# Layer norms of a graph network: statistics per tile, normalisation per group of tiles

### Which function is being tuned?

```python
def _L2_gnn_ref(...):
    ...
    update = _gelu(combined @ uW1 + ub1) @ uW2 + ub2
    h = x + update
    mu = jnp.mean(h, axis=-1, keepdims=True)
    var = jnp.mean(jnp.square(h - mu), axis=-1, keepdims=True)
    return (h - mu) * jax.lax.rsqrt(var + 1e-05) * ln_g + ln_b
...
    h = jnp.maximum(_layernorm(x, axis=-1), 0.0)
    x = x + _L0_gnn_ref(h, edge_index, ...)
    h = jnp.maximum(_layernorm(x, axis=-1), 0.0)
    x = x + _L1_gnn_ref(h, edge_index, ...)          # two graph convolutions, numbers 3 and 4
    h = jnp.maximum(_layernorm(x, axis=-1), 0.0)
    x = x + _L2_gnn_ref(h, edge_index, ...)          # the gated edge layer
    h = jnp.maximum(_layernorm(x, axis=-1), 0.0)
    x = x + _L3_gnn_ref(h, ..., src, dst)            # attention over edges, four heads
    return x
```

### What was edited?

The sum, mean and variance passes are replaced by one bn_stats for each tile, which gives count, mean and spread of the even and of the odd features; a few operations on 128x49 join them for all tiles. In the dense stage before the second norm, and in the dense stage before the third layer's inner norm, these bn_stats follow each group's eviction; at the third norm they follow each tile of convolution 4. Subtraction and scaling are done by group: two groups before a dense stage, and group g+2 after the eviction of group g. TensorE waits for each group. For convolution 3 the ReLU moves into ScalarE's copy of the transposed tiles. In the inner norm ScalarE subtracts and scales tile by tile, and VectorE applies the gain, adds to X and takes the statistics for the fourth norm, group by group.

```diff
-            def dense(h_in, ws):
+            def dense(h_in, ws, by_group=False):
 
                 w_0, cols = WEIGHTS.index(ws[0]), len(ws) * D
                 w_all = W[:, w_0:w_0 + len(ws), :].rearrange("p n f -> p (n f)")
-                at["stage"] += 1
-                pe.wait_ge(nodes_ready, at["stage"])
+                before = at["stage"]
+                at["stage"] += GROUPS if by_group else 1
+                if not by_group:
+                    pe.wait_ge(nodes_ready, at["stage"])
 
                 def turn(g):
                     k = at["turn"] + g
+                    if by_group:
+                        pe.wait_ge(nodes_ready, before + g + 1)
...
             def dense_heads(h_in):
 
-                at["stage"] += 1
-                assert at["stage"] == FAST_STAGES
-                pe.wait_ge(nodes_ready, at["stage"])
+                assert at["stage"] + 1 == FAST_STAGES
                 pe.wait_ge(weights_landed, 16)
 
                 def turn(g):
                     k = at["turn"] + g
+                    pe.wait_ge(nodes_ready, FAST_STAGES + g)
                     wait(pe, hT_ready, k - 1)
...
-            def dense(n_w=1, cast=False):
+            def dense(n_w=1, cast=False, of=ACT.Copy):
...
-                    act.activation(hT[:, k % 2, 0:cols], p_tr[k % 2][0:D, 0:cols], ACT.Copy).then_inc(hT_ready, 1)
+                    act.activation(hT[:, k % 2, 0:cols], p_tr[k % 2][0:D, 0:cols], of).then_inc(hT_ready, 1)
...
+            def scale_nodes():
+
+                at["root"] += 1
+                act.wait_ge(stats_wanted, at["root"])
+                for g in range(GROUPS):
+                    for t in tiles_of(g):
+                        op = act.activation(H[:, t, :], V[:, t, :], ACT.Identity, bias=st[:, 4, t:t + 1],
+                                            scale=st[:, 2, t:t + 1])
+                        if t == 0:
+                            op.then_inc(stats_ready, 1)
+                    op.then_inc(scaled_ready, 1)
...
-                dense(cast=fast)
+                dense(cast=fast, of=ACT.Relu)
...
+                scale_nodes()
...
+            def measure(of, one):
+
+                dve.bn_stats(out=spread[:, one, :].rearrange("p o k -> p (o k)"),
+                             in_=of[:, one, :].rearrange("p o f -> p (o f)"))
+
+            def measure_group(of, g):
+                dve.drain()
+                for t in tiles_of(g):
+                    measure(of, slice(t, t + 1))
+
+            def invert_spreads():
+
+                evens, odds = spread[:, :, 1], spread[:, :, 4]
+                dve.drain()
+                dve.tensor_tensor(st[:, 3, :], evens, odds, ALU.add)
+                dve.tensor_tensor(st[:, 2, :], evens, odds, ALU.subtract)
+                dve.tensor_tensor(st[:, 0, :], spread[:, :, 2], spread[:, :, 5], ALU.add)
+                dve.drain()
+                dve.tensor_scalar(st[:, 3, :], st[:, 3, :], 0.5, None, ALU.mult)
+                dve.tensor_tensor(st[:, 2, :], st[:, 2, :], st[:, 2, :], ALU.mult)
+                dve.drain()
+                dve.scalar_tensor_tensor(out=st[:, 0, :], in0=st[:, 2, :], scalar=D / 4.0, in1=st[:, 0, :], op0=ALU.mult,
+                                         op1=ALU.add)
+                dve.drain()
+                rsqrt(1e-5, 1.0 / D)
+
+            def centre_tiles(g):
+
+                for t in tiles_of(g):
+                    op = dve.tensor_scalar(H[:, t, :], X[:, t, :], st[:, 3, t:t + 1], st[:, 2, t:t + 1], ALU.subtract,
+                                           ALU.mult)
+                op.then_inc(nodes_ready, 1)
+
+            def norm_group(g):
+
+                group = slice(GRP * g, GRP * g + len(tiles_of(g)))
+
+                def pair(k):
+                    return st[:, k, group].unsqueeze(2).to_broadcast([P, len(tiles_of(g)), D])
+                dve.tensor_tensor(H[:, group, :], X[:, group, :], pair(3), ALU.subtract)
+                dve.drain()
+                dve.scalar_tensor_tensor(out=H[:, group, :], in0=H[:, group, :], scalar=0.0, in1=pair(2), op0=ALU.max,
+                                         op1=ALU.mult).then_inc(nodes_ready, 1)
 
...
             def dense(tos, ready=False, biases=None, factor=None, base=None, table=False,
-                      split=None, listed=False):
+                      split=None, listed=False, ahead=None, behind=None):
 
 
 
                 if ready:
                     dve.sem_inc(nodes_ready, 1)
+                if ahead:
+                    ahead(0)
+                    ahead(1)
                 for g in range(GROUPS):
                     for tiles_in in bank_tiles(g, len(tos)):
                         dve.wait_ge(product, at["mm"] + 1)
@@ -1764,6 +1803,10 @@
                         split_group(g - 1, split)
                     if listed and 0 <= g - LISTS_FROM < SETS:
                         prepare_lists(g - LISTS_FROM)
+                    if ahead and g + 2 < GROUPS:
+                        ahead(g + 2)
+                    if behind:
+                        behind(g)
                 if split is not None:
                     split_group(GROUPS - 1, split)
                 dve.drain()
@@ -1961,6 +2004,8 @@
 
             def dense_heads():
 
...
             def dense_heads():
 
+                norm_group(0)
+                norm_group(1)
                 dve.wait_ge(values_cleared, 3)
                 for g in range(GROUPS):
                     n_t = len(tiles_of(g))
@@ -1972,6 +2017,9 @@
                                     p_mm[at["mm"] % 2][:, 0:n_t * D].rearrange("p (t e f) -> p t e f", t=n_t, e=HEADS)
                                     ).then_inc(product_used, 1)
                     at["mm"] += 1
+                    if g + 2 < GROUPS:
+                        norm_group(g + 2)
+                dve.drain()
 
             def finish_heads(b):
 
...
-                dense([X], base=X)
-
-                norm(H, X, T, relu=True)
+                dense([X], base=X, behind=lambda g: measure_group(X, g))
+                invert_spreads()
 
                 def prelu(of, tmp):
 
@@ -2056,22 +2103,23 @@
                     dve.drain()
                     dve.scalar_tensor_tensor(out=H[:, of, :], in0=AGG[:, of, 0:D], scalar=0.0, in1=tmp[:, of, :],
                                              op0=ALU.max, op1=ALU.add)
-                convolution(3, "L1_gnn_b1", prelu)
+                convolution(3, "L1_gnn_b1", prelu, ahead=centre_tiles)
                 dve.drain()
                 dve.sem_inc(nodes_ready, 1)
 
                 def to_x(of, tmp):
                     dve.tensor_tensor(X[:, of, :], X[:, of, :], AGG[:, of, 0:D], ALU.add)
                     dve.drain()
-                    moments(H, X, tmp, of)
+                    for one in [of] if fast else [slice(t, t + 1) for t in range(TILES)]:
+                        measure(X, one)
                 convolution(4, "L1_gnn_b2", to_x)
 
                 if fast:
                     dve.sem_inc(nodes_settled, 1)
-                norm(H, X, T, relu=True, centred=True)
+                invert_spreads()
                 if fast:
                     dve.memset(R[:, :, :, :], 0.0)
-                dense([T, V], biases=["L2_gnn_mb1", "L2_gnn_gb1"], table=True)
+                dense([T, V], biases=["L2_gnn_mb1", "L2_gnn_gb1"], table=True, ahead=norm_group)
 
                 dve.wait_ge(table_stored, 16 * GROUPS * (2 if fast else CONVS + 2))
                 dense([T], ready=True, biases=["L2_gnn_ub1"])
@@ -2093,20 +2141,27 @@
                 dense([T], ready=True, base=T)
                 dve.sem_inc(gelu_wanted, 1)
                 dve.wait_ge(gelu_nodes, 1)
-                dense([V], ready=True, base=H)
-                norm(H, V, T)
-                dve.tensor_tensor(H[:, :, :], H[:, :, :], per_feature("L2_gnn_ln_g"), ALU.mult)
-                dve.drain()
-                add_to_x(H[:, :, :])
-
-                norm(H, X, T, relu=True)
+                dense([V], ready=True, base=H, behind=lambda g: measure_group(V, g))
+                invert_spreads()
+                at["root"] += 1
+                dve.scalar_tensor_tensor(out=st[:, 4, :], in0=st[:, 3, :], scalar=-1.0, in1=st[:, 2, :], op0=ALU.mult,
+                                         op1=ALU.mult).then_inc(stats_wanted, 1)
+                for g in range(GROUPS):
+                    group = slice(GRP * g, GRP * g + len(tiles_of(g)))
+                    dve.wait_ge(scaled_ready, g + 1)
+                    dve.tensor_tensor(H[:, group, :], H[:, group, :], B[:, bias_index("L2_gnn_ln_g"), :].unsqueeze(1)
+                                      .to_broadcast([P, len(tiles_of(g)), D]), ALU.mult)
+                    dve.drain()
+                    dve.tensor_tensor(X[:, group, :], X[:, group, :], H[:, group, :], ALU.add)
+                    measure_group(X, g)
+                invert_spreads()
                 if fast:
                     dense_heads()
```

(47 more changed lines are left out.)

### What did one profiled run look like?

How to read it: one execution, slowest core, us unless ns; L and a number is a source line. 1 busy time by engine, 2 the same in 40 slices (tenths; PEclk the granted TensorE clock), 3 DMA queues, 4 the chain that set the end, 5 groups by cost and what they waited for, 6 DMA issues and landing times.

```text
span 5948.3 us, 95155 instructions
## 1 busy us (share of the span) xinstructions
PE 4881.9 (82%) x32966; PEld 2872.2 (48%) x32966; DVE 3746.2 (63%) x6197; ACT 2502.4 (42%) x4261; POOL 2868.5 (48%) x3038
## 2 busy tenths in 40 slices
PE   5888899997999966666666666665599999999999
PEld 3777777786777743333333333333433333333334
DVE  7999723225244455555555555554589999999996
ACT  5777400001000033333333333331267777777775
POOL 3100000000000077777777777775067777777775
PEclk9999999998999987777777877776699999999997
DMA  2333486884868644444444444442011121111210
GB/s 65 141 151 154 169 268 210 267 252 137 269 207 268 205 122 131 136 130 133 134 130 137 131 130 137 130 132 69 7 50 52 53 59 52 52 52 52 58 53 20
DMA packets 296193, 759.01 MB, mean 128 GB/s; under 512 B 81000, under 2 KB 183464, under 8 KB 289704
## 3 DMA queue, kind: packets, MB, share of 16 engines
q1 hardware_dynamic: 217352, 595.36, 31.1%
q0 software_dynamic: 78624, 160.79, 10.1%
HBM read 589.77 MB, written 166.22 MB: 127 GB/s over the span
## 4 chain that ended last, share of the span: by engine, by line
PE 50%; POOL 26%; DVE 11%; issue 10%; DVEq 2%; ACT 1%; DMA 1%; SPq 0%; POOLq 0%
POOL GA L716 25%; PE p_e L1012 20%; PE p_e L1137 12%; PE p_tr L1150 10%; PE p_mm L1121 3%; PE p_mm L977 1%; DVE VA L1621 1%; DVE GA L1621 1%; DVE R L1621 1%; DVE GA L1623 1%; POOL VA L716 1%; PE p_tr L964 1%; DVE M L1621 1%; DVEq L1785 1%; PE p_tr L922 1%
## 5 line engine op out<-in xcount | busy, mean ns | idle before, releaser
L716 POOL DMA_INDIRECT GA<-table_mg,VA x1568 | 1492.0, 952 | 1926.8 <-DMA table_mg<-VA 1423.9
L2000 DVE TENSOR_TENSOR VA<-VA,p_mm 128x1024 f32<-128x1024 f32 (+1 forms) x1274 | 1418.5, 1156 | 159.1 <-POOL VA L815 144.9
L815 POOL TENSOR_SCALAR VA<-VA 128x1024 f32<-128x1024 f32 (+1 forms) x1274 | 1241.5, 993 | 492.2 <-ACT VA L1394 487.8
L1050 PE MATMUL p_e<-GA,C 128*128 128x384 f32 x896 | 558.8, 798 | 693.4 <-DMA GA<-table_mg,VA 693.4
L1394 ACT ACTIVATE VA<-p_e 128x1024 f32<-128x1024 f32 (+1 forms) x637 | 621.6, 976 | 378.2 <-PE p_e L1137 378.1
L1050 PEld LDWEIGHTS p_e<-GA,C 128*128 128x128 f32 x896 | 270.8, 317 | 957.1 <-DMA GA<-table_mg,VA 761.7
L1150 PE MATMUL p_tr<-VA,GA 128*32 128x512 f32 (+1 forms) x5096 | 659.0, 591 | 0.1
L1820 DVE TENSOR_TENSOR M<-GA,p_mm 128x1344 f32<-128x1344 f32 x112 | 174.1, 1554 | 744.1 <-ACT GA L1343 744.0
L1343 ACT ACTIVATE GA<-p_e 128x384 f32<-128x384 f32 x448 | 220.0, 491 | 998.5 <-PE p_e L1050 998.5
L1012 PE MATMUL p_e<-GA,VA 128*128 128x288 bf16 x4802 | 609.4, 287 | 11.2 <-DVEq L1769 11.2
L1012 PE MATMUL p_e<-GA 128*128 128x288 bf16 x4802 | 608.2, 287 | 10.8 <-DVEq L1769 10.8
(11 more groups left out here) (221 smaller groups left out, 7501.1 us busy)
## 6 DMA issues: line engine op xcount, KB each, us to landing
GA<-adj SPq DMA_DIRECT2D x98, 800.0 KB, 4.7
VA<-adj SPq DMA_DIRECT2D x98, 800.0 KB, 4.7
run_m<-R SPq DMA_DIRECT2D x112, 700.0 KB, 3.8
GA<-adj SPq DMA_DIRECT2D x98, 768.0 KB, 4.6
VA<-adj SPq DMA_DIRECT2D x98, 768.0 KB, 4.5
H<-adj SPq DMA_DIRECT2D x56, 896.0 KB, 5.2
adj<-GA SPq DMA_DIRECT2D x25, 1568.0 KB, 5.2
adj<-VA SPq DMA_DIRECT2D x24, 1568.0 KB, 5.2
```

The lines of the kernel that those rows point to most:

```text
L716: pool.indirect_dma_start(out=to, out_offset=None, in_=of, in_offset=bass.IndirectOffsetOnAxis(ap=at, axis=0)).then_inc(s, 16)
L815: pool.tensor_scalar(e, e, HIGH, LOW, ALU.min, ALU.max).then_inc(clipped, 1)
L1050: pe.matmul(p_h[k][0:CH, 0:4 * D].rearrange("p (a f) -> p a f", a=2), C[0:CH, C_ID:C_ID + CH], G[0:CH, h, 2 * k:2 * k + 2, 0:2 * D], start ...
L2000: dve.tensor_tensor(e, e, p_mm[n % 2][:, 0:across(b)].unsqueeze(1).to_broadcast([P, 2, across(b)]), ALU.mult).then_inc(weighed, 1)
```

### How fast was the old version?

| what | before |
|---|---|
| time, median of 3 runs | 5940.47 us (5939.35 to 5940.93) |
| profiled execution, its own time | 5950.08 us |
| span of the profile | 5948.3 us |
| granted TensorE clock, mean | 0.898 |
| busy share: PE, PEld, DVE, ACT, POOL | 82%, 48%, 63%, 42%, 48% |
| chain that ended last, by engine | PE 50%, POOL 26%, DVE 11%, issue 10% |

### Did it help?

The kernel now needs 0.85% more time.

The changed kernel takes 5990.3 us (median of 8 runs, 5980.54 to 6006.43); the kernel before, over 10 runs, 5939.9 us. The ratio is 1.0085, 95% interval 1.007 to 1.010: 50 us slower. The profiled execution took 6006.0 us, with a span of 6004.1 us and a mean clock of 0.882 (0.898 before). The eight runs lie in two clusters, four at 5,981 us and four at 5,999 to 6,006, so the median falls between them where no run lies; the profiled execution belongs to the upper one.

What follows compares the result with a forecast made beforehand. The prediction took VectorE to bound the kernel where the change acts. Removed 22 + 4 + 31 = 57 us, added about 30 + 28 + 21 = 79, net 22 us slower: 5,962 us, range 5,942 to 5,986.

Steps and rivals of the forecast that it cites:

- What the change removes: Whole-array norm passes while TensorE idles: 22 us less at the second norm, 4 at the third, 31 before the heads' stage.
- The ring: In eleven groups of three dense stages, eviction, normalisation, transposes and products follow one another: about 79 us added.
- the clock in the ring: TensorE's granted clock in the three stages: convolution 3's round 4.5 us at full, 5.8 at half; third layer's 3.9 or 5.7.
- The sum: Time added in the three dense stages: about 30 us in convolution 3's, 28 in the third layer's, 21 in the heads'.
- The way to the other side: VectorE's own load alone paces the three stages, which grow some 7 + 8 + 1 us; about 5,900 us; chance of faster 0.08.

### Why was the prediction right in its direction and too small in its size?

**The main cause.** The kernel became 50 us slower (5990.3 for 5939.9) because the change closed a ring of waits in three dense stages. TensorE transposes group g+2 after the products of g and before those of g+1; VectorE normalised g+2 only after it had evicted g. So in eleven groups of each stage the two engines took turns. These stages grew from 106 to 221 us in the traces. With only the order changed, normalisation of g+2 ahead of the wait for the products of g, and all work kept, they took 116 us and the kernel 5876.5 us, 45 us less than the kernel before (5921.8 on that chip).

**What the change removes: right in the sum, by two errors that cancel.** The forecast was 22 us at the second norm, 4 at the third and 31 at the inner and fourth, 57 in all. The two traces show 22.3, 1.2 and 34.3, 57.8 in all. At the third norm VectorE's clearing of R, 2.4 us, had run beside TensorE's transposes; with the first groups normalised behind it, it stands in their way, and the forecast had not counted it. At the inner and fourth norm TensorE's pause, counted from its last product, shrank from 67.8 to 36.7 us, by the 31 that were forecast. The other 3.2 us are luck: in the dense stage ahead of the pause TensorE reached full clock 13 us after its start, where the kernel before took 19.

**The ring: right, and the rounds of two stages too, at a given clock.** The forecast gave a round of convolution 3's stage 5.8 us at half clock and 4.5 at full; the trace shows 5.88 at 0.50, and a round at full clock took 4.65 us when the pauses were partly filled with transposes that nobody reads. The third layer's stage was put at 5.7 us at half clock and measured 5.70. That the wait alone suffices was shown in the kernel before: with TensorE's transposes waiting for an empty signal after each eviction and no work moved, convolution 3's stage went from 31.5 to 60.9 us.

**The step that failed: the clock in the ring.** The sum took about the middle between half and full clock for two stages (30 and 28 us added) and full clock for the heads' stage (21). Measured were 39.2, 41.8 and 34.3, 115.3 us instead of 79. The granted clock was 0.50 throughout the first two stages and 0.70 in the third, where it had been 0.77, about 0.9 and 0.87. The forecast's own figures for half clock, 38 and 40 us, would have come near for the first two. For the heads' stage it had no term for a lower clock at all: the projections took some 3.2 us for 1.85, which adds 1.4 us a round to the 1.9 that were forecast. With that the kernel ended above the range (5,986 us) by 4 us. That it ended just outside is chance: four of its eight runs took 5,981 us and four 5,999 to 6,006. The trace is of an upper one, so the 115.3 us belong to those, and what the three stages take in the quicker runs no trace shows. The forecast was too low for both, 22 us slower for 41 in the quicker runs and some 62 in the others.

The clock depends on what TensorE does in the pauses. TensorE, idle for 3.1, 2.0 and 1.7 us of each round, was granted 0.50, 0.50 and 0.70; with transposes that nobody reads put into these pauses it was granted 0.77 to 0.99, and the same stages took 174 us instead of 221. On one chip the two kernels took 5935.3 and 6005.0 us. So of the 105 us that the order costs these stages, at least 47 to 49 are the clock, which was still not full everywhere, and the rest is mostly engines that wait for each other. The Trainium skill, page "TensorE: Matmul & The Clock Gate", section "What's actually happening", says that "the default state is throttled, and activity releases the throttle". The filled pauses agree with it, 0.77 to 0.99 for 0.50 to 0.70. One stage does not: in the kernel that normalises ahead of the eviction, the clock of convolution 3's stage stayed at 0.50 for 21 us in which TensorE was busy for about 2.8 of every 3 us. Which activity brings full clock back in such rounds stays open.

**The way to the other side.** The forecast's rival, that VectorE's own load paces the stages and the kernel takes 5,900 us, needed the overlap that the order forbade. Given that overlap it is what happens: with normalisation ahead of the eviction a round of convolution 3's stage is 2.96 us of unbroken VectorE work, the three stages grow by 10 us where the rival had 16, and the kernel takes 45 us less than the one before.

### What carries over to other kernels?

Before work is moved into a pipelined stage, follow one round through both engines' programs: what is to be ready for turn g+2 must be issued ahead of the wait that turn g's consumer makes, or the stages of the pipeline run one after another, although every engine is half idle. When a ring lets TensorE pause in each round, take half clock as its price: with pauses of 1.7 to 3.1 us the granted clock was 0.50 to 0.70 here, and the middle of the two clocks was too cheap. The same work issued one wait earlier turned a loss of 50 us into a gain of 45. And look at what stands between the norm and the stage: a clearing that had run beside TensorE came to stand ahead of it and took back 2.4 us.

### What did the runs show of the hardware?

Extra matmuls can make a kernel faster: 6 to 12 transposes a round that nobody reads took 49 us off the three stages of the changed kernel, and 53 us off the profiled execution (6004.7 to 5951.9 us), since the other matmuls then ran at a higher granted clock. Short pauses did less harm than I had thought: in the kernel before, with TensorE made to wait for each eviction and nothing else moved, pauses of 0.68 us a round left the heads' stage a granted clock of 0.96, and pauses of 0.85 us left the third layer's stage 0.93; with the change's pauses of 1.7 and 2.0 us these stages had 0.70 and 0.50. But short pauses do not ensure full clock: with the normalisation ahead of the eviction the pauses were 0.21 us and the clock stayed at 0.50 for 21 us of convolution 3's stage. A bn_stats over 96 features took 248 ns, and four in a row 0.74 us on the chain, against 253 ns for one sum over the same tile.
